# State-space stage: z of a quarter projected one loop later, x and z weights on semaphores of their own

## What was changed

z of quarter q is projected, passed through tanh and gated in loop q+1, where quarter q is scanned. The first loop so projects x alone, and the last loop projects z of the last quarter. The weights of x and of z have semaphores of their own, and each load waits only for its own half of the buffer. The last quarter's z uses one bank, because the other takes the last output product. The gate tile has two buffers instead of three.

```diff
-            NY = 3
+            NY = 2
...
-            win_in = [sem(f"win_in{i}") for i in range(2)]
+            win_in = [[sem(f"win_{z}_in{i}") for i in range(2)] for z in "xz"]
...
-                return yz[:, (q + 1) % NY]
+                return yz[:, q % NY]
...
-                            if q < NQ:
-                                slot(q, N * j + n)
+                            slot(q, N * j + n)
...
+            def z_bank(q, u):
+
+                return bank_z[u % 2 if q < NQ - 1 else 0]
...
-                    for q in range(NQ):
+                    for q in range(NQ + 1):
                         with sp.Fori(0, JD // 2) as jj:
                             for b in range(2):
-                                sp.wait_ge(z_mm, JD * q + 2 * jj + b + 1)
-                                for z in range(2):
+                                for z in range(0 if q < NQ else 1, 2 if q > 0 else 1):
+                                    sp.wait_ge((x_mm, z_mm)[z], JD * (q - z) + 2 * jj + b + 1)
                                     sp.dma_start(Win[:, b, z, :, :], a["L0_attn_W_in"][
                                         :, ds(z * DI + (2 * jj + b) * P, P)].rearrange("(k p) n -> p k n", p=P)
-                                        ).then_inc(win_in[b], 16)
+                                        ).then_inc(win_in[z][b], 16)
+                        if q == NQ:
+                            break
...
                         if k == 0 and z == 0:
-                            pe.wait_ge(win_in[w], 16 * (U - w) + 32)
+                            pe.wait_ge(win_in[0][w], 8 * (U - w) + 16)
                             pe.wait_ge(x_cp, U + 1)
                         elif k == 0:
-                            pe.wait_ge(zg, U + 1)
-                        mm = pe.matmul(cols((bank_x, bank_z[w])[z]), Win[:, w, z, k, :],
+                            pe.wait_ge(win_in[1][w], 8 * (U - w) + 16)
+                            pe.wait_ge(zg, U + (1 if q < NQ - 1 else 2))
+                        mm = pe.matmul(cols(bank_x if z == 0 else z_bank(q, u)), Win[:, w, z, k, :],
...
-                                    project(q, u, z, k)
+                                    if 0 <= q - z < NQ:
+                                        project(q - z, u, z, k)
+                        if q == NQ:
+                            return
...
-                    def last_out(j, banks=(bank_x, bank_z[0])):
+                    def last_out(j, banks=(bank_x, bank_z[1])):
...
-                                    what(q, u, k)
+                                    if 0 <= q - (what is tanh_z) < NQ:
+                                        what(q - (what is tanh_z), u, k)
...
-                                    what(q, u, part)
+                                    if 0 <= q - (what is gate_z) < NQ:
+                                        what(q - (what is gate_z), u, part)
```

More of the change, by code:

```diff
@@ L866, in slot @@
                         for k in range(TAPS):
-                            for u in units(T, ADD[k], UNIT):
+                            for u in units(T, ADD[k], UNIT) if q < NQ else ():
                                 add_tap(q, u, k)
@@ L883, in _ @@
                 def _(pe):
-                    for s, v in ((z_mm, 2), (y_mm, 4)):
+                    for s, v in ((x_mm, 2), (z_mm, 2), (y_mm, 4)):
                         pe.sem_inc(s, v)
@@ L977, in pad_x @@
                         U, w = JD * q + u, u % 2
-                        act.wait_ge(x_mm, U + 1)
+                        act.wait_ge(x_mm, 2 + U + 1)
                         act.wait_ge(added, TAPS * (U + 1))
@@ L1001, in tanh_z @@
                         act.wait_ge(zg, 2 + U)
-                        act.activation(th[:, 1, :], cols(bank_z[u % 2]), ACT.Tanh, scale=0.5).then_inc(z_th, 1)
+                        act.activation(th[:, 1, :], cols(z_bank(q, u)), ACT.Tanh, scale=0.5).then_inc(z_th, 1)
                     def tanh_x(q, u, k):
@@ L1070, in gate_z @@
                         dve.wait_ge(z_th, JD * q + u + 1)
-                        dve.scalar_tensor_tensor(yz[:, q % NY, u, :], th[:, 1, :], 1.0, cols(bank_z[u % 2]),
+                        dve.scalar_tensor_tensor(yz[:, q % NY, u, :], th[:, 1, :], 1.0, cols(z_bank(q, u)),
                                                  ALU.add, ALU.mult).then_inc(zg, 1)
@@ L1092, in slot @@
                                 for u in units(T, first + part, every):
-                                    what(q, u, part)
-                        if T in (SUM, SUM + 1):
+                                    if 0 <= q - (what is gate_z) < NQ:
+                                        what(q - (what is gate_z), u, part)
+                        if T in (SUM, SUM + 1) and q < NQ:
                             dve.wait_ge(ln_ok, q + 1)
@@ L1136, in add_out @@
                         xr = xres[:, TQ * q + t, :]
-                        bank = bank_d if q < NQ - 1 else (bank_x, bank_z[0])[t]
+                        bank = bank_d if q < NQ - 1 else (bank_x, bank_z[1])[t]
                         dve.tensor_tensor(xr, xr, bank[:, :], ALU.add).then_inc(o_ad, 1)
```

## The computation

```python
xz = x @ W_in                                  # 1024 x 512 by 512 x 2048
x_e, z = jnp.split(xz, 2, axis=-1)
xc = silu(conv_1d_4_taps(x_e, conv_w) + conv_b)
x_dbl = xc @ W_x                               # delta_r, B, C
delta = softplus(delta_r @ W_dt + b_dt)
deltaA = exp(delta[..., None] * A)
deltaB_x = delta[..., None] * Bmat[:, :, None, :] * xc[..., None]
H = scan(deltaA, deltaB_x)                     # 16 states per channel
y = einsum('bldn,bln->bld', H, Cmat) + xc * D
y = y * silu(z)                                # z is needed only here
return y @ W_out
```

## The kernel as it stood

| | before |
|---|---|
| median of 3 runs | 1923.55 us (1922.89 to 1924.87) |
| profiled execution, its own time | 1925.69 us |
| its span | 1923.8 us |
| TensorE matmul busy | 1676.8 us (87%) |
| VectorE busy | 1394.5 us (72%) |
| ScalarE busy | 1079.7 us (56%) |
| GpSimd busy | 525.6 us (27%) |
| first projection, first scan, last scan's gate | 740.5, 813.1, 1392.2 us |

### Its profile

The page is one execution under the profiler, slowest core; times in us unless marked ns, Lnnn a source line. Parts: engine busy times, 40 slices in busy tenths (PEclk is TensorE's granted clock), DMA queues, the critical chain, the costliest instruction groups (busy, mean ns, idle before and its releaser), DMA issues. The chain is left out here.

```text
span 1923.8 us, 26956 instructions
## 1 busy us (share of the span) xinstructions
PE 1676.8 (87%) x7634; PEld 1267.9 (66%) x7634; DVE 1394.5 (72%) x2431; ACT 1079.7 (56%) x1945; POOL 525.6 (27%) x696
## 2 busy tenths in 40 slices
PE   6799999999999986598799798888745999999991
PEld 4488888888888864365376365444344888888881
DVE  4254655546555452499999999999944999999983
ACT  3644444444444434566566666654414888888871
POOL 0200000000000003288688688677612000000003
PEclk9999999999999987799799799889956999999996
DMA  5000011000110004411210210200082355362104
GB/s 202 22 30 31 30 48 41 30 30 30 47 52 21 1 1 125 132 55 53 69 53 19 106 45 23 89 1 1 0 290 77 120 197 200 122 244 77 33 17 142
DMA packets 84032, 139.72 MB, mean 73 GB/s; under 512 B 8112, under 2 KB 41024, under 8 KB 83952
## 3 DMA queue, kind: packets, MB, share of 16 engines
q1 hardware_dynamic: 78496, 121.27, 18.6%
q0 software_dynamic: 5456, 17.54, 2.8%
HBM read 227.27 MB, written 18.48 MB: 128 GB/s over the span
## 5 line engine op out<-in xcount | busy, mean ns | idle before, releaser
L877 POOL TENSOR_TENSOR state_C<-state,BC_rows 128x256 f32<-128x256 f32 x512 | 391.5, 765 | 166.4 <-DVE state L1159 156.2
L958 PE MATMUL bankY<-state_C,ident 128*128 128x256 f32 x1024 | 360.1, 450 | 86.8 <-POOL state_C L877 84.5
L1159 DVE TENSOR_TENSOR_SCAN state<-dA,bank_dx 128x256 f32<-128x256 f32 x512 | 345.6, 675 | 13.5 <-DVE bank_dx L1117 8.6
L958 PEld LDWEIGHTS bankY<-state_C,ident 128*128 128x128 f32 x1024 | 184.5, 208 | 242.0 <-POOL state_C L877 200.8
L1045 ACT ACTIVATE dA<-delta,channel_params 128x252 f32<-128x252 f32 x512 | 248.2, 501 | 131.4 <-DVE state L1159 129.1
L642 DVE TENSOR_REDUCE neg_max<-bankS 128x1 f32<-128x512 f32 x128 | 88.3, 691 | 216.9 <-PE bankS L507 211.6
L1117 DVE TENSOR_TENSOR bank_dx<-bank_dx,BC_rows 128x256 f32<-128x256 f32 x512 | 211.1, 413 | 1.1
L246 PE MATMUL bankJ<-Wv_HL,ctxT_HL 128*128 128x512 f32 x768 | 193.2, 402 | 1.5 <-DVE ctxT_HL L259 1.5
L246 PE MATMUL bankJ<-ctxT_HL,Wk_HL 128*128 128x512 f32 x768 | 192.0, 399 | 0.0
L850 POOL DMA_DIRECT2D channel_params<-in_L_attn_A_log x1 | 0.9, 911 | 642.3 <-POOLq L126 642.3
L246 PEld LDWEIGHTS bankJ<-Wv_HL,ctxT_HL 128*128 128x128 f32 x768 | 143.6, 192 | 30.8 <-issue 1.9
(11 more groups left out here) (207 smaller groups left out, 2803.4 us busy)
## 6 DMA issues: line engine op xcount, KB each, us to landing
Ve<-in_L_ffn_V SPq DMA_DIRECT2D x25, 2048.0 KB
We<-in_L_ffn_W SPq DMA_DIRECT2D x25, 2048.0 KB
Woe<-in_L_ffn_W_out SPq DMA_DIRECT2D x25, 2048.0 KB
ctx_rows<-in_ctx SPq DMA_DIRECT2D x16, 1024.0 KB, 6.0
Win<-in_L_attn_W_in SPq DMA_DIRECT2D x64, 256.0 KB, 3.1
BC_rows<-bc_scratch SPq DMA_DIRECT2D x16, 1024.0 KB, 10.8
slot_rows_scratch<-zeros SPq DMA_DIRECT2D x16, 368.0 KB
slot_rows<-slot_rows_scratch SPq DMA_DIRECT2D x23, 256.0 KB, 2.8
```

Of the source, the lines that this page charges most:

```text
L877: pl.tensor_tensor(hc[:, n % 4, :], hs[:, n % 4, :], BC[:, q % 2, 1, n, :], ALU.mult).then_inc(hc_ok, 1)
L958: pe.matmul(bankY[j % 2][:, 0:QT], ident[:, :], hc[:, n % 4, :], start=(n == 0), stop=(n == N - 1)).then_inc(y_mm, 1)
L1159: dve.tensor_tensor_scan(hs[:, n % 4, :], dA[:, i % NA, :], bx[i % NX], 0.0, ALU.mult, ALU.add).then_inc(sc, 1)
```

## Forecast, written ahead of the run

The first loop was taken as bound by TensorE's projections and weight loads, the last by VectorE. First loop -7.5 us and last loop +4.0 us sum to -3.5 us, 1920.0 us; range 1915.5 to 1924.5 us.

## On the chip

New time over old: 1.0017, so close to no change.

| | before | after |
|---|---|---|
| median of 17 runs | 1922.55 us | 1926.68 us |
| ratio of the runs, 95% interval | | 1.0017 (1.0010 to 1.0024) |
| profiled execution, its own time | 1925.69 us | 1924.72 us |
| its span | 1923.8 us | 1922.9 us |
| first scan, last scan | 813.12, 1388.8 us | 808.30, 1389.0 us |

The change makes the kernel slower by 0.17%, 3.3 us by the ratio. The two profiled executions stand the other way round: each is one execution, and the 17 timed ones spread over 4 to 7 us (1918.3 to 1924.9 us before, 1923.5 to 1927.9 us after), so that pair must not be read as the result. What repeats from execution to execution has to be found in it first.

What follows compares the result with a forecast made beforehand.

Steps and rivals of the forecast that it cites:

- The last loop, predicted +4.0 us: Last loop: eight gates of 0.396 us on saturated VectorE, 3.2 us, plus 0.8 us for 14 us of TensorE passes.
- The first loop, predicted -7.5 us: First loop: 8.0 us go from the steps between units, 1.5 us taken off for clock, parameters about 1 us sooner.
- Seven such steps: First loop: seven steps between units' conv starts at 3.46 us, 24.2 us instead of 32.2 us, so 8.0 us go.
- TensorE's clock, allowed 1.5 us: First loop: TensorE partly idle, bursts 3.6 to 3.8 us at lower clock, period about 4.1 us; some units lose 1.5 us.
- Channel parameters, predicted 1 us sooner: First loop: channel parameters behind 0.5 MB less weights should arrive about 1 us sooner.
- The middle loops, predicted unchanged: Loops between first and last: they keep their work.
- The way to a slower kernel: Half clock leaves 3.5 us gained in first loop; z drags 128 last-loop scans, +6.4 us: 1926.5 us; slower 0.08.

Runs made afterwards that it cites:

- second profiled execution of the change: The changed kernel run once more without any edit, for a second profile of it; it took 1929.48 us.

## Looking back

### Why the prediction was wrong

The kernel became 0.17% slower (3.3 us by the ratio of 1.0017, interval 1.0010 to 1.0024), where 3.5 us faster was forecast. The main cause: the work moved from the first loop to the last costs 4.42 us in the last, and the first loop gives nothing for it in the usual execution (76.5 us before, 76.56 us after). There TensorE stood still for up to 8.03 us until a weight load that ran beside a 2 MB load had landed, and then ran at half clock. The loss of 4.42 us with no gain lies within the interval of the ratio, 1.9 to 4.6 us. Leaving out the last quarter's z altogether brought the kernel back to the time of before (ratio 1.0003, interval 0.9993 to 1.0012), which says both at once. In what follows a unit is 128 of the 1024 channels, and the stop is TensorE's wait for the third unit's part of W_in.

**The last loop, predicted +4.0 us: +4.42 us. The sum was near, its terms were not.** First scan to last scan of the last quarter took 125.33 us in two profiled executions of the kernel before and 129.75 us in two of the change. The prediction had 3.2 us for the eight gates on VectorE and 0.8 us for TensorE's passes. With the gates alone left out the loop took 125.34 us, so the gates cost all of it and the passes nothing; that two errors nearly cancelled was luck. A gate costs 0.55 us on average, more than the 0.393 us that it takes itself. The timeline of the second profiled execution of the change shows the two kinds on VectorE (start us, us, line, operation):

```profile
1277.00 0.40 DVE L1083 SCALAR_TENSOR_TENSOR yz<-tanh,bank_z 128x256 f32<-128x256 f32 x1
...
1285.46 0.39 DVE L1083 SCALAR_TENSOR_TENSOR yz<-tanh,bank_z 128x256 f32<-128x256 f32 x1
1285.77 0.86 DVE L1144 SCALAR_TENSOR_TENSOR yz<-y_sum,yz 128x256 f32<-128x256 f32 x1
```

A gate that stands between two scans adds 0.33 us to the unit (from its first scan to that of the next unit, 16.06 against 15.73 us where there is one such gate). A gate directly ahead of the product that multiplies into yz adds 0.77 us (17.10 against 16.33 us), because that product then takes 0.86 us instead of 0.40. Four of each make 4.40 us.

**The first loop, predicted -7.5 us: -4.1 us in the profiled execution, about 0 in the usual one. This is the step that failed.** From the first W_in issue to the first scan it took 76.74 and 76.23 us before; of four executions with the changed first loop one took 72.59 us and three 75.73 to 76.56 us. The prediction read the distance between two units whose x was ready early, 3.46 us, and multiplied it by seven: "Seven such steps are 24.2 us, so 8.0 us go." The distance was right, 3.39 us was measured where the clock was full. But one of the seven steps in the kernel before held the stop of 5.83 us for the third unit's weights, and the prediction let that stop vanish with half the W_in bytes.

It does not. In three of those four executions the load of 256 KB for the third unit was issued 0.7 to 0.9 us after the 2 MB of Wout, the output weights, and landed 0.2 us behind them, with stops of 5.44, 7.68 and 8.03 us; in the last of these Wout was issued at 742.56 and landed 11.7 us later, and the burst that waited for W_in began at 754.46. The W_in load was issued 4 us earlier than in the kernel before and landed at about the same time (754.42 against 754.92 us). While both were under way the two queues moved nearly equal numbers of packets, 244 and 233 in 3 us, but one of W_in is 512 bytes and one of Wout 4096. In the fourth execution, the profiled one, W_in was issued 0.39 us after Wout, 419 of its 512 packets had started by 746 us, it landed 3.6 us ahead of Wout, and the stop was 4.87 us.

With Wout loaded behind the convolutions the changed kernel's first loop took 65.75 us instead of 76.56 us, and the kernel 7.7 us less than the change. The kernel before, with Wout loaded so late, took 69.79 us in its first loop. So without the stop moving z gains 4.0 us there, which the last loop takes back, and the two kernels come out even (ratios 0.9977, 0.9967 to 0.9987, and 0.9965, 0.9953 to 0.9977).

**TensorE's clock, allowed 1.5 us: about 4.5 us.** That bursts would be slower was in the prediction, with the right period (4.1 us forecast, 4.3 us measured), as was its reason; the size was wrong. Behind the stop of 8.03 us three bursts took 3.75 to 3.78 us, 4.3 us apart, at a granted clock of 0.50, which is 1.2 GHz. From the third unit's burst to x_dbl (the product that follows the convolutions) it took 27.85 us, where with Wout loaded late, and the clock full through all its bursts, it took 25.4 us: 2.4 us less. In the kernel before, with two bursts per unit, the clock was back at 1.00, 2.4 GHz, within the first unit behind the stop, after 6.8 us at half clock; with x alone it took 10.2 us even behind the shorter stop of 4.87 us. So the six units from the stop to x_dbl took 27.7 and 28.4 us with z, no more than without it. And x_dbl's start to the first scan took 28.7 to 28.9 us before and 30.7 to 31.0 us after, 2.1 us more: the 16 passes of x_dbl start after 6.5 us of idle instead of 3.5 us and take 6.3 us instead of 5.1, and the eight dt products behind them (the projections to delta) reach half clock sooner. The Trainium skill, "TensorE: Matmul & The Clock Gate", section "HAM oscillation — how this bites in real kernels", tells of a kernel whose TensorE waits for a DMA ahead of each group of matmuls and starts each at the lower clock. The trace agrees, with 0.50 granted from the stop of 8.03 us on. That keeping TensorE busy ahead of x_dbl would save those 2.1 us was not tried.

**The sum of the first loop, then.** From the first W_in issue to the third unit's burst: 20.3 and 19.0 us before, 17.8 us in the second profiled execution of the change, so 1.8 us gained. From there to x_dbl: nothing. From x_dbl to the first scan: 2.1 us lost. That is 76.5 us before and 76.6 us after.

**Channel parameters, predicted 1 us sooner: 1.8 to 3.0 us sooner.** The first conv_sum began 11.1 and 9.9 us after the first load's issue before, 8.1 us after it in both executions of the change. It bought nothing, as the stop comes behind it.

**The middle loops, predicted unchanged: right** (450.4 us before, 450.9 and 450.7 us after; another execution of before had 446.0 us with less time at half clock).

The way to a slower kernel that the prediction named (half clock in the first loop, and scans slowed in the last) had the first part of the truth, and its time of 1926.5 us lies beside the measured 1926.68 us. That was luck: it put the gain at 3.5 us, where there was none, and the loss at 6.4 us, where it was 4.42 us, and on scans held up throughout, where the last three units, which have no gate of z, took 15.73, 15.73 and 14.04 us in both kernels.

### What to carry to other kernels

When work leaves a stretch, check each step's own limit before multiplying a good one: a wait for a DMA that runs beside a larger one can end with the larger one, and halving the bytes of the small one did not help here. Issue loads in the order in which they are needed; moving one 2 MB load that is first used more than 200 us later gave 0.35% in the kernel before, more than any shift of z. Work that is moved to an engine without idle time costs about its length there, and more where it slows the instruction behind it (0.33 us or 0.77 us for a gate of 0.39 us), and removing matmuls from a stretch that waits in between can leave those that stay at half clock for longer.

### What the runs showed of the hardware that was not expected

- A 256 KB load by the SyncE queue issued 0.4 us after a 2 MB load by GpSimd landed 8.4 us after its issue; issued 0.7 to 0.9 us after it, it landed after 10.3 to 11.2 us, 0.2 us behind the large one. With the large load out of the way the same load took 4.3 us and the later ones 2.5 to 2.8 us. The Trainium skill, "DMA: Bandwidth & Descriptors", section "Issuing engines are not separate DMA queues", says that loads from different engines run on the same 16 DMA engines and interleave. The trace agrees: from 748 to 751 us it shows 244 packets of one queue and 233 of the other. As the packets were 4096 and 512 bytes, the small load got 0.12 MB of 1.12 MB. Why it had started no packet before 746.7 us in that execution, 3.4 us after its issue, stays open.
- TensorE held full clock over 27 us with bursts of 1.97 us every 3.39 us, once it had it; behind a stop of 5 to 8 us its next bursts took 3.75 to 3.78 us every 4.3 us, for two units in one execution and for three in the others.
- VectorE's product into yz took 0.86 us directly behind a gate, and 0.40 us behind a scan. In the kernel before the gate wrote another of the three buffers of yz than the product, and the product took 0.86 us there too. A product into another tile, of delta and xc, took 0.96 us directly behind a subtraction in 12 of 15 cases, and 0.40 to 0.64 us behind a scan. So the instruction in front matters and a common buffer is not needed; what in it does this is not known.
- The last loop of one kernel repeats to 0.01 us (125.33 to 125.34 us in five executions of kernels without the gates there, 129.75 us in three with them), even where the clock fell for 10 us in it, while the sum over states is off the path.
